# A routed feed-forward kernel: one region of row slots per expert, filled in three batches while the closing of the second attention still runs

## The edit

Each expert gets a region of 2048 slots of its own, so a row's slot is the expert's number times 2048 plus its rank, and one tile more stands behind the last region. All 129 tiles of slots are filled ahead with rows that name no token, in 17 transfers of up to 8 tiles, at 17 of the attention's steps, in place of one transfer of 23 tiles. Picking, counting and placing are done for tiles 0 to 3, 4 to 7 and 8 to 15 apart, between the quarters' norms, and each batch of rows is sent when its slots are known; the logits of the batches lie in banks of their own. The constants are set at the start of the closing. The sum of the residuals is made in four parts. A second table tells the slot row of each of the 23 tiles (the spare tile for tiles that no expert needs), and SyncE reads it before each load. The engines' work in the expert loop stays as it is.

The diff, cut; the old closing and routing that it removes stand in the kernel above.

```diff
+REGION = B * T
+NO_TILE = E * REGION
+CLEARED = 8
...
+CLEARS = -(-(NO_TILE // P + 1) // CLEARED)
+CLEAR = dict(zip(sorted(TURN_MAXIMA)[6:6 + CLEARS], range(CLEARS)))
+assert len(CLEAR) == CLEARS
...
-        m["slots"] = nc.dram_tensor("slots", (SLOT_TILES * P, ROW), F32, kind="Internal").ap()
+        m["slots"] = nc.dram_tensor("slots", (NO_TILE + P, ROW), F32, kind="Internal").ap()
...
             w = load_experts(nc, inner, m, t, sem)
-            closed = w["closed"] = close_attention(nc, inner, block, m, "a2", m["x1"], m["x2"], False, sem, gate=w)
-            closed["first"]()
-            closed["second"]()
-            closed["back"]()
-            experts(nc, inner, block, m, w, out, sem)
+            route = prepare_routing(nc, inner, block, m, w, sem)
+            close_and_route(nc, inner, block, m, w, route, sem)
...
-            if s == 0:
-
-                sp.wait_ge(row_set, 2)
-                sp.dma_start(m["slots"].rearrange("(n p) d -> p n d", p=P),
-                             no_token[:].unsqueeze(1).to_broadcast([P, SLOT_TILES, ROW])
-                             ).then_inc(m["slots_cleared"], 16)
...
+            if s in CLEAR:
+                tiles = slice(CLEARED * CLEAR[s], min(CLEARED * CLEAR[s] + CLEARED, NO_TILE // P + 1))
+
+                sp.wait_ge(row_set, 2)
+                sp.dma_start(m["slots"].rearrange("(n p) d -> p n d", p=P)[:, tiles, :],
+                             no_token[:].unsqueeze(1).to_broadcast([P, tiles.stop - tiles.start, ROW])
+                             ).then_inc(m["slots_cleared"], 16)
...
+def prepare_routing(nc, ctx, block, m, w, sem):
...
+    @block.gpsimd
+    def _(pool):
+        nc.gpsimd.memset(r["power"][:], -0.5)
+        nc.gpsimd.memset(r["eps"][:], EPS).then_inc(r["set_up"], 1)
...
+        nc.gpsimd.iota(r["base"][:], pattern=[[REGION, E]], base=0, channel_multiplier=0,
+                       allow_small_or_imprecise_dtypes=True)
...
+        nc.gpsimd.iota(r["tile_row"][:], pattern=[[P, SLOT_TILES]], base=0, channel_multiplier=0,
+                       allow_small_or_imprecise_dtypes=True)
...
+    return r
...
+def close_and_route(nc, ctx, block, m, w, r, sem):
...
+    BATCHES = ((0, 1), (1, 2), (2, 4))
...
+    ranks = m["mx"][:, 0:CH]
+
+    logit_bank = [m["po"], m["mx"][:, CH:2 * CH], m["mx"][:, 2 * CH:3 * CH]]
+    total, hat = m["x2"], rows[:, :, 0:D]
...
+        def gate_logits(g):
+            to = logit_bank[next(k for k, (start, stop) in enumerate(BATCHES) if g < stop)]
...
+        def count(k):
+            t0, t1 = G * BATCHES[k][0], G * BATCHES[k][1]
+            end = t1 + (t1 == TILES)
+            pe.wait_ge(chosen_set, k + 2)
+            if k == 0:
+                pe.wait_ge(r["selected"], 1)
+            nc.tensor.matmul(ranks[:, E * t0:E * end], r["earlier"][:],
+                             chosen[:, t0:end, :].rearrange("p n e -> p (n e)"), start=True, stop=False)
+            before = list(range(end - 1))
+            for i in before:
+                to = max(t0, i + 1)
+                mm = nc.tensor.matmul(ranks[:, E * to:E * end].rearrange("p (n e) -> p n e", e=E), r["ones"][:],
+                                      chosen[:, i:i + 1, :].to_broadcast([P, end - to, E]),
+                                      start=False, stop=(i == before[-1]))
+            mm.then_inc(ranked, 1)
+        turn_attention(0)
+        turn_attention(1)
+        multiply(0)
+        turn_attention(2)
+        multiply(1)
+        turn_attention(3)
+        multiply(2)
+        multiply(3)
+        turn_hat(0)
+        gate_logits(0)
+        turn_hat(1)
+        gate_logits(1)
+        count(0)
+        turn_hat(2)
+        gate_logits(2)
+        count(1)
+        turn_hat(3)
+        gate_logits(3)
+        count(2)
...
+        def add_x(g):
+            tiles = slice(G * g, G * g + G)
+            nc.gpsimd.tensor_tensor(rows[:, tiles, D:2 * D], total[:, tiles, :], m["x1"][:, tiles, :], ALU.add
+                                    ).then_inc(x_added, 1)
+        def send(k):
+            pool.wait_ge(slots_set, k + 1)
+            pool.wait_ge(x_added, BATCHES[k][1])
+            pool.wait_ge(normed, G * BATCHES[k][1])
+            if k == 0:
+                pool.wait_ge(r["numbered"], 1)
+                pool.wait_ge(m["slots_cleared"], 16 * CLEARS)
+            for i in range(G * BATCHES[k][0], G * BATCHES[k][1]):
+                nc.gpsimd.indirect_dma_start(out=m["slots"], out_offset=bass.IndirectOffsetOnAxis(slot[:, i, :], 0),
+                                             in_=rows[:, i, :], in_offset=None).then_inc(r["routed"], 16)
+        scale(0)
+        scale(1)
+        add_x(0)
+        scale(2)
+        scale(3)
+        add_x(1)
+        add_x(2)
+        send(0)
+        send(1)
+        add_x(3)
+        send(2)
...
+        def choose(k):
+            t = slice(G * BATCHES[k][0], G * BATCHES[k][1])
+            cells = [P, t.stop - t.start, E]
+            dve.wait_ge(logits_made, BATCHES[k][1])
+            if k == 0:
+                dve.wait_ge(w["gate_in"], 32)
+                dve.wait_ge(r["set_up"], 3)
+            link(nc.vector.tensor_tensor(logits[:, t, :], logit_bank[k][:, E * t.start:E * t.stop].rearrange("p (n e) -> p n e", e=E),
+                                         w["gate_b"][:].unsqueeze(1).to_broadcast(cells), ALU.add))
+            link(nc.vector.tensor_reduce(best[:, t, :], logits[:, t, :], X, ALU.max))
+            link(nc.vector.tensor_tensor(top[:, t, :], logits[:, t, :], best[:, t, :].to_broadcast(cells), ALU.is_equal))
+            link(nc.vector.tensor_tensor(ranked_of[:, t, :], top[:, t, :], r["rank"][:].unsqueeze(1).to_broadcast(cells),
+                                         ALU.mult))
+            link(nc.vector.tensor_reduce(best_rank[:, t, :], ranked_of[:, t, :], X, ALU.max))
+            nc.vector.tensor_tensor(chosen[:, t, :], ranked_of[:, t, :], best_rank[:, t, :].to_broadcast(cells),
+                                    ALU.is_equal).then_inc(chosen_set, 1)
+        def find_places(k):
+            t = slice(G * BATCHES[k][0], G * BATCHES[k][1])
+            cells = [P, t.stop - t.start, E]
+            dve.wait_ge(ranked, k + 1)
+            dve.wait_ge(r["selected"], 1)
+            link(nc.vector.tensor_tensor(place[:, t, :], ranks[:, E * t.start:E * t.stop].rearrange("p (n e) -> p n e", e=E),
+                                         r["base"][:].unsqueeze(1).to_broadcast(cells), ALU.add))
+            link(nc.vector.tensor_tensor(placed[:, t, :], place[:, t, :], chosen[:, t, :], ALU.mult))
+            link(nc.vector.tensor_reduce(at[:, t, :], placed[:, t, :], X, ALU.add))
+            nc.vector.tensor_copy(slot[:, t, :], at[:, t, :]).then_inc(slots_set, 1)
+        def find_tiles():
+            counts = ranks[:, E * TILES:E * (TILES + 1)].unsqueeze(2)
+            link(nc.vector.tensor_tensor(over[:], counts.to_broadcast([P, E, TILES]),
+                                         r["edges"][:].unsqueeze(1).to_broadcast([P, E, TILES]), ALU.is_gt))
+            link(nc.vector.tensor_reduce(tiles_of[:], over[:], X, ALU.add))
+            link(nc.vector.tensor_tensor(firsts[:], r["before"][:],
+                                         tiles_of[:].rearrange("p e o -> p o e").to_broadcast([P, E, E]), ALU.mult))
+            link(nc.vector.tensor_reduce(first[:], firsts[:], X, ALU.add))
+            link(nc.vector.tensor_tensor(last[:], first[:], tiles_of[:], ALU.add))
+            cells = [P, SLOT_TILES, E]
+            link(nc.vector.tensor_tensor(passed[:], r["tile_no"][:].unsqueeze(2).to_broadcast(cells),
+                                         last[:].rearrange("p e o -> p o e").to_broadcast(cells), ALU.is_ge))
+            link(nc.vector.tensor_reduce(expert[:], passed[:], X, ALU.add))
+            link(nc.vector.tensor_scalar(r["expert_of"][:], expert[:].rearrange("p n o -> p (n o)"), float(E - 1), None,
+                                         ALU.min))
+            link(nc.vector.tensor_scalar(skipped[:], tiles_of[:], -float(P), float(REGION), ALU.mult, ALU.add))
+            link(nc.vector.tensor_tensor(skips[:], passed[:],
+                                         skipped[:].rearrange("p e o -> p o e").to_broadcast(cells), ALU.mult))
+            link(nc.vector.tensor_reduce(row[:], skips[:], X, ALU.add))
+            link(nc.vector.tensor_tensor(row_at[:], row[:].rearrange("p n o -> p (n o)"), r["tile_row"][:], ALU.add))
+            nc.vector.tensor_scalar(r["row_of"][:], row_at[:], float(NO_TILE), None, ALU.min
+                                    ).then_inc(r["tables_set"], 1)
+        nc.vector.memset(chosen[:, TILES:TILES + 1, :], 0.0).then_inc(chosen_set, 1)
+        add(0)
+        add(1)
+        normalise(0)
+        add(2)
+        normalise(1)
+        add(3)
+        choose(0)
+        normalise(2)
+        find_places(0)
+        choose(1)
+        normalise(3)
+        find_places(1)
+        choose(2)
+        find_places(2)
```

(305 more changed lines are left out.)

## The computation

```
x = _layernorm(x + attn(x, ...), axis=-1)
# the feed-forward block
x = x + _msa(_layernorm(x, ln1_w, ln1_b), w_qkv, w_proj)
h = _layernorm(x, ln2_w, ln2_b)
logits = h @ gate_w + gate_b
one_hot = jax.nn.one_hot(jnp.argmax(logits, axis=-1), E)
y = einsum('teh,ehd->ted', gelu(einsum('td,edh->teh', h, w1)), w2)
x = x + einsum('te,ted->td', one_hot, y)
# and the outer residual with the norm around it
```

## The kernel as it stood

| | us |
|---|---|
| median of three runs | 812.3 |
| the profiled execution | 813.53 |
| its span | 811.7 |
| TensorE busy | 678.9 (84%) |
| VectorE busy | 621.2 (77%) |
| ScalarE busy | 491.8 (61%) |
| GpSimd busy | 249.4 (31%) |

### One profiled run, no edit

One profiled execution on the slowest core, in us unless ns is written; L12 is line 12 of the kernel. 1 busy time (PEld: TensorE's weight loads), 2 busy tenths in 40 slices (PEclk: granted clock), 3 DMA queues, 4 the chain that ended last, 5 costly groups with the idle time before them and its releaser, 6 DMA issues. The chain is left out here.

```text
span 811.7 us, 15441 instructions
## 1 busy us (share of the span) xinstructions
PE 678.9 (84%) x5342; PEld 256.6 (32%) x5343; DVE 621.2 (77%) x1516; ACT 491.8 (61%) x660; POOL 249.4 (31%) x529
## 2 busy tenths in 40 slices
PE   5636979988779888898999999999999999641994
PEld 3311222233233322232322222222222221530884
DVE  6878878888856879998799999999999960430564
ACT  1502766766658646666877777777777789300541
POOL 5631233224574422236400000000000000255586
PEclk9955999999989999999999999999999999855998
DMA  5342721211202022220022202010000000513120
GB/s 129 108 115 70 203 75 36 60 29 35 60 1 79 4 59 60 61 60 2 2 79 60 60 2 56 6 48 14 1 2 1 2 3 1 176 58 121 53 85 23
DMA packets 35833, 42.59 MB, mean 52 GB/s; under 512 B 8808, under 2 KB 25753, under 8 KB 35761
## 3 DMA queue, kind: packets, MB, share of 16 engines
q1 hardware_dynamic: 32848, 36.82, 16.8%
q0 software_dynamic: 2304, 3.75, 1.4%
q10 hardware_dynamic: 608, 1.07, 0.6%
HBM read 28.74 MB, written 12.93 MB: 51 GB/s over the span
## 5 line engine op out<-in xcount | busy, mean ns | idle before, releaser
L987 ACT ACTIVATE probs<-st 128x1024 f32<-128x1024 f32 x448 | 393.1, 930 | 129.6 <-PE st L845 127.1
L1101 DVE TENSOR_REDUCE maxima<-mx 128x1 f32<-128x512 f32 x624 | 394.3, 683 | 28.4 <-PE mx L828 25.6
L862 PE MATMUL po<-probs,vt 128*9 128x512 f32 (+3 forms) x1792 | 215.3, 552 | 5.4 <-POOL probs L719 5.0
L828 PE MATMUL mx<-km,qm 64*128 64x512 bf16 (+3 forms) x840 | 157.5, 366 | 42.7 <-DVE maxima L1101 29.4
L845 PE MATMUL st<-qm,km 64*128 64x512 bf16 (+3 forms) x896 | 160.3, 357 | 3.5 <-DMA qe<-mparts 2.0
L845 PE MATMUL st<-qe,ke 64*128 64x512 bf16 (+3 forms) x896 | 160.0, 357 | 0.0
L828 PEld LDWEIGHTS mx<-km,qm 64*128 64x128 bf16 x840 | 47.7, 93 | 244.6 <-issue 132.8
L1097 DVE CUSTOM_DVE_ANT_0 masked_scores<-mask,mx 128x256 bf16<-128x256 f32 (+3 forms) x216 | 96.4, 488 | 25.3 <-PE mx L828 24.3
L700 POOL TENSOR_TENSOR msplit<-negmax,zeros 128x16 bf16<-128x16 f32 x32 | 7.1, 221 | 274.1 <-DVE negmax L1106 274.1
L719 POOL TENSOR_SCALAR_AFFINE_SELECT probs<-probs 128x256 f32<-128x256 f32 x128 | 50.5, 408 | 94.6 <-ACT probs L987 94.3
L845 PEld LDWEIGHTS st<-qm,km 64*128 64x128 bf16 x896 | 45.6, 95 | 42.9 <-ACT probs L987 18.6
(11 more groups left out here) (186 smaller groups left out, 637.4 us busy)
## 6 DMA issues: line engine op xcount, KB each, us to landing
qm<-parts_q SPq DMA_DIRECT2D x60, 96.0 KB
km<-parts_k SPq DMA_DIRECT2D x60, 96.0 KB
w<-in_L_ffn_w SPq DMA_DIRECT2D x8, 512.0 KB, 7.9
qe<-mparts SPq DMA_DIRECT2D x192, 2.0 KB
slots<-no_token SPq DMA_DIRECT2D x1, 2955.5 KB, 15.8
moe_taken<-slots SPq DMA_DIRECT2D x23, 128.5 KB, 2.1
qm<-parts_q SPq DMA_DIRECT2D x30, 64.0 KB
km<-parts_k SPq DMA_DIRECT2D x30, 64.0 KB
```

The lines of the kernel that those rows point to most:

```text
L828: nc.tensor.matmul(bank(key)[:, 0:w], qm[rows, n % SLOTS, qb // QPC, pair, qb % QPC * P:qb % QPC * P + P], km[rows, n % SLOTS, pair, ck * ...
L862: mm = nc.tensor.matmul(po[VW * j:VW * j + VD, q0:CH], vt[:, b, kb, H // 2 * half + PAIRS * g + pair, :], probs[:, (2 * s + pair) % PROBS, ...
L987: nc.scalar.activation(probs[:, (2 * s + pair) % PROBS, :, 0:w], st[pair][:, :, 0:w], ACT.Exp).then_inc(exp_done, 1)
L1101: nc.vector.tensor_reduce(to, scores, X, ALU.max).then_inc(taken(key)[0], 1)
```

## A guess before measuring

The prediction took the closing's chain before the first expert load as exposed, with GpSimd becoming its bound. Loads about 8.5 us earlier, less 1 us for the table read, gave 804.8 us, range 801.5 to 808.5 (8 times in 10).

## Timing with the edit

Change in run time: -0.78%.

The changed kernel takes 806.31 us (median of 9 runs, 804.87 to 808.56) against 812.56 us of the kernel before in the same comparison (9 runs): a ratio of 0.9922, 95% interval 0.9902 to 0.9942, so about 6.3 us less. The profiled execution took 805.38 us, its span is 803.1.

What follows compares the result with a forecast made beforehand.

Steps and rivals of the forecast that it cites:

- the main term: Closing, before the first expert load: sends starting before all slots are known make the loads begin about 8.5 us earlier.
- The sends of rows leave the exposed chain: Closing: first sends go during the second closing, near 714; the last starts near 734.6 against 743.10.
- GpSimd becomes the bound, and VectorE has every batch before GpSimd comes to it: Closing: GpSimd's sums and sends set the time; VectorE and TensorE have the third batch before GpSimd reaches it near 725.
- the forecast's 714: Closing: first send starts near 714, two sums of about 1.1 us after GpSimd's fourth-quarter scaling ends at 711.0.
- The table's read before the first load costs 1 us: Start of expert loads: SyncE's table read before the first load gives back 1 us of the gain.
- The loop stays as it is: Expert loop: the loop over 23 tiles stays, with no time counted for it.
- The clears count nothing, and the way to the slower side is that they hold up the queue: Attention: 17 clears, some 5.5 us each, cost nothing; otherwise they delay maxima and stacked operands; chance of slower 0.05.
- the forecast's rate: Clearing in the attention: 2955.5 KB took 15.8 us, by that rate some 5.5 us for each of 17 transfers.
- The 822 us of the slower way: Attention: if each of 17 clears cost 1 us, 17 less 7.5 gives about 822 us; chance of slower 0.05.

## Review

### Why the prediction was right, and where its terms were off

The forecast was 804.8 us, 7.5 us less (801.5 to 808.5); measured were 806.31 us, 6.3 us less. Direction and main mechanism held: the kernel is faster because the sends of rows start before the last slots are known. One step failed, on who waits for whom between GpSimd and VectorE, which left the main term 1.5 us short, and the loop gave back 0.57 us that weren't counted. Part of the nearness is luck: 1 us was put down for the first load, and the pair of profiles shows only 0.25, because the last rows landed 0.83 us faster than before. All times below named "into the closing" count from its first issue, the load of the gate's weights, at 696.90 us in the profile of the kernel before and at 694.45 in that of the kernel after.

*The sends of rows leave the exposed chain.* Right, and the main cause. Before, 16 sends of 1.28 us each stood one after the other behind the last slot; now the first starts 18.11 us into the closing instead of 27.04, 8.93 us earlier, and the last at 39.23 instead of 46.20, 6.97 earlier. With the same code but all sends held until the last slots were known, the kernel took 816.35 us, 10 us more than the change and 4.8 us more than the kernel before: the rest of the change, taken together, doesn't pay. (Some 1 us of the 10 is that run's own: there three sums, not two, held VectorE's normalisations, 4.09 us against 3.13.)

*GpSimd becomes the bound, and VectorE has every batch before GpSimd comes to it.* This step failed. In the kernel after, GpSimd waited 1.39 us for the first batch's slots and 0.83 us for the third's.

```profile
712.10 0.17 DVE L1461 CAST a_slot<-a_at 128x4 int32<-128x4 f32 x1
712.56 1.17 POOL L1385 DMA_INDIRECT slots<-rows,a_slot  x1 [1.39 <-DVE a_slot L1461]
...
724.36 0.17 DVE L1461 CAST a_slot<-a_at 128x8 int32<-128x8 f32 x1
724.80 0.98 POOL L1385 DMA_INDIRECT slots<-rows,a_slot  x1 [0.83 <-DVE a_slot L1461]
```

This timeline of the kernel after shows that the first and the third batch start on the cast that ends their slots. VectorE was late because GpSimd's own sums held it up: four normalisations beside two sums took 3.13 us instead of 1.1, and the third batch's product beside the fourth sum took 1.85 us instead of 0.22. With the sums left out of the changed kernel, the normalisations and the product fell back to 1.11 and 0.22 us, the last send started 3.80 us earlier, and the kernel took 802.74 us. An estimate from these rows: without the hold the first batch's slots would have been ready at 710.25 and the third's at 722.90, before GpSimd's sums ended at 711.17 and 723.97, and neither wait would be there. The forecast counted the sums as GpSimd time only, 1.1 us each (1.27 measured); it didn't ask what VectorE does meanwhile. In place of 8.5 us the last send gained 6.97. Two thirds of the 1.53 us are lost before the first send (18.11 us into the closing, where the forecast's 714 is 17.1) and the rest before the last. The forecast's own terms give 734.3 for the last send, not 734.6: it starts fifteen sends after the first, not sixteen.

The Trainium skill, page "SBUF — State Buffer", section "Who interferes with whom", says that VectorE and GpSimd share a port pair that one instruction holds as an exclusive lock, that a VectorE operation with two SBUF inputs contends with a GpSimd one that reads SBUF, and that VectorE's operations with scalars can contend too, in their two-port modes. The trace agrees on when VectorE came free: the product, of two such inputs, ended at 724.07, 0.10 us after the sum beside it, which ended at 723.97. Which of the two held the ports first the records don't show, as the product's begins 0.48 us ahead of the sum's; nor does a run show the mode of the normalisations.

*The table's read before the first load costs 1 us.* Right in size for the read, but in this pair of profiles the first load came only 0.25 us later behind the last send. The chain of waits in the kernel after:

```profile
733.68 2.48 DMA slots<-rows,a_slot
736.19 0.04 issue
736.23 0.49 SPq L1586
...
737.25 0.37 SPq L1587
```

From the landing at 736.16 to the first load's issue at 737.25 pass 1.09 us. In the kernel before the load followed the landing at once:

```profile
743.10 3.31 DMA slots<-rows,moe_slot
746.42 2.08 DMA moe_taken<-slots
```

There the last rows landed 3.31 us after their send's start, here after 2.48. So the load was issued 3.32 us after the last send before and 3.57 after, and gained 6.72 us, nearly as much as the send. The quick landing isn't shown to come from the change: with the old routing and only the clears changed, a second profile has 2.68 us, and there the load was issued 2.70 us after the last send:

```profile
740.68 2.68 DMA slots<-rows,moe_slot
743.36 0.02 issue
743.38 2.00 DMA moe_taken<-slots
```

Against that profile the first load comes 0.87 us later behind its send, close to the 1 us of the forecast.

*The loop stays as it is.* Nearly. SyncE now reads the table before each load, and TensorE's weight load waited 1.09 us for the second tile where before it waited 0.27; that the reads cause this fits the trace, but no run tests it. From the first load to the end pass 65.85 us against 65.28 before, 0.57 more.

*The clears count nothing, and the way to the slower side is that they hold up the queue.* The first half held, though a full transfer took 6.9 us to land where the forecast's rate gave 5.5: with the 17 clears alone the kernel before took 811.81 us against 811.55, ratio 0.9997 (0.9977 to 1.0017). The 822 us of the slower way are excluded. That a profiled pair shows the attention 2.45 us shorter isn't counted as gain: the runs with the clears alone show none, though their interval leaves up to 1.9 us open.

The sum as measured is 6.97 for the last send, less 0.25 from there to the first load, less 0.57 in the loop: 6.15 us of the profiled pair, and the medians say 6.25. Against the second profile of the old routing, the one with only the clears changed (its closing starts at 694.20, its span is 808.6), the last send gains 7.25 us, the first load 6.38 and the end 5.75.

### What to carry to other kernels

Where a stage needs all of its inputs only to number them, giving each class room for the worst case lets the moves begin with the first batch; the price was memory filled under the attention, 129 tiles for 23, which cost no time that the runs show, and a table read of about 1 us ahead of the first load. When work is moved to run beside another engine, write down what that engine does in the same microseconds: a sum that runs on GpSimd still cost VectorE most of its length, 2.0 us beside two sums of 2.49 us and 1.6 beside one of 1.27. The next thing to move here is that sum, worth some 3 us by the run without it, if it can be made where neither VectorE nor GpSimd is waited for; that wasn't tried. The 3 us are an estimate: medians of the two comparisons give 3.6 (806.31 less 802.74), the gains over the kernel before, each in its own comparison, 2.6 (8.81 less 6.25).

### What the runs showed of the hardware that was not expected

Some VectorE instructions beside a GpSimd addition aren't slowed in part, they wait to its end. Four normalisations of 1.08 to 1.11 us together took 3.13 us beside two additions (2.49 us) and 4.09 us beside three (3.71 us), ending 0.35 and 0.09 us after the last addition. One by one they took 0.34, 1.40, 1.30 and 0.33 us beside the two additions of 1.27 and 1.26: each addition held one normalisation. Beside three additions it was 0.34, 1.39, 1.30 and 1.30. Not every VectorE instruction is held: the statistics of the third quarter took 0.87 us beside the first addition, as they do with no addition near.

```profile
703.13 1.26 POOL L1372 TENSOR_TENSOR rows<-x 128x512 f32<-128x512 f32 x1
703.34 0.87 DVE L1419 BATCH_NORM_STATS2 a_stats<-x 128x6 f32<-128x128 f32 x4
```

Beside GpSimd's sends of rows, too, the next four normalisations, at 713.39, took 1.11 us, and the two sends 1.17 and 1.06 us.

A transfer of 2955.5 KB in front of small ones on the same queue goes with a long issue behind it: in the trace of the kernel before, one of the 2 KB transfers of maxima right behind the clear took 7.9 us to issue, where the median of the 192 is 0.62.

```profile
86.00 0.40 SPq L682 DMA_DIRECT2D slots<-no_token  x1
86.44 11.28 SPq L653 DMA_DIRECT2D qe<-mparts  x6
```

In the four traces with 17 smaller clears none took over 1.25 us. What that is worth in time isn't shown.
